# Attention and FP4 feed-forward on one core: another opening of the kernel, and other places for what VectorE and GpSimd do

## The chip, the cores and the metric

The kernel runs on one core of a Trainium2 chip. The metric is the device time of one execution in microseconds (us). The engines are TensorE (PE, its weight loads PEld), VectorE (DVE), ScalarE (ACT), GpSimd (POOL) and SyncE (SP), which here only issues DMAs. They run their own programs and meet at semaphores.

## The reference

`x` is (2, 1024, 256) in float32. What is computed, cut to what matters:

```python
x1 = layernorm(x * s1)                       # s1, s2: halves of cond (2, 512)
q = einsum(x1, q_weight) * q_dc              # *_dc: rsqrt(sum(weight^2 * style^2) + 1e-8)
k = einsum(x1, k_weight) * k_dc              # 16 heads of 16 channels
v = einsum(x1, v_weight) * v_dc * s2
attn = softmax(q @ k.T / 4)                  # per batch and head, 1024 x 1024
y = einsum(attn @ v, w_weight) * w_dc + einsum(v, u_weight) * u_dc
out = x + einsum(mxfp4(y), mxfp4(ffn_weight)) + bias
```

`mxfp4` scales blocks of 32 by powers of two and rounds to 4-bit values.

## The kernel before, in words

The attention works on four pairs r (batch, half of the channels), each with 8 heads. A pair has two groups a of four heads, and each group two halves of 512 queries, which gives chunks of 8 steps, one for each 128 keys: 16 chunks, 128 steps g. In iteration g of its loop (from -2 on, `LAG` is 2) TensorE issues `scores(g + 2)` (L1137, four products), then a job of `spare_at[g]` if there is one, and then `weighted_v(g)` (L1155, eight passes). ScalarE takes the exponentials of the scores (L611), two instructions a step. At the end of a chunk (g = 7, 15, 23, ...) VectorE normalises the weighted sums in `normalise`; its transpose out of the bank (L811) frees that bank for the next chunk.

The spare jobs are the projections and transposes that later pairs and the output need. They all use one bank, so one starts only after VectorE has emptied the one before (`empty_spare`, semaphore `spare_free`). The order of all work is written out by hand in `order` (opening), `spare_at` (loop) and in the `if g == ...` lines of VectorE.

For the accuracy of the scores each of q and k is split into a high and a low part (`parts`: high by L560 or L866, low by L708). The parts of a head are then interleaved over partitions in `q_stack` and `k_stack`: 4 DMAs of 128 KB for each of q and k and each of two tiles jp, 16 for a group (`load_stacks`, `load_tile`, L299). TensorE's `wait_tile` stands before a group's first scores. The squares of the high parts give the lengths of q and k (`norm` jobs), from which `choose_path` sets a flag for a general path with row maxima, which isn't taken here.

Opening: x of batch 0 comes in two halves, is styled by VectorE and GpSimd, normalised, transposed (`xT`), projected (`qk`), split, and stacked by DMAs of SyncE, ScalarE and GpSimd. During these DMAs TensorE projects the four pairs of v tiles of batch 0 and ScalarE copies them. In the loop GpSimd styles x of batch 1, squares, copies v to `v_cur` (`stage_v`) and adds the bias to x (`add_bias`). VectorE takes the sums of squares (L683) and the rest of the demodulation (`remaining_demodulation`, g=15) and the second normalisation (g=0 and g=16).

SyncE's program has one order. Its part around the second pair is this, the same in both kernels:

```python
            sp.wait_ge(demod_done, 4)
            with nc.allow_non_contiguous_dma("four values a partition"):
                for b in range(B):
                    sp.dma_start(demod_dram[b].rearrange("m c p -> p (m c)"), demod[:, 2, demod_cols(b, (3, 4))]).then_inc(demod_stored, 16)
            load_stacks(1, 0)
            sp.wait_ge(demod_stored, 16 * B)
```

`demod_done` reaches 4 at the end of `remaining_demodulation`.

Of the kernel before, what the change touches and what calls it, by code (L numbers as in the profile page):

```python
# [23 lines left out]
SAFE_SCORE = 64.0  # L24

# [13 lines left out]
def adaln_ffn_program(nc, x, cond, q_weight, k_weight, v_weight, w_weight, u_weight,  # L39
# [10 lines left out]
    QH = S // BANK  # L50
    NB = H // QUANT_BLOCK
# [31 lines left out]
    def last_step(r, a):  # L83
# [5 lines left out]
    order = [("wT", 0), ("wT", 1), ("xT", 0, 0, 0), ("xT", 0, 1, 0), ("qk", 0, 0, 0), ("qk", 0, 1, 0), ("wT", 2),  # L89
             ("xT", 0, 0, 1), ("xT", 0, 1, 1), ("qk", 0, 0, 1), ("qk", 0, 1, 1)]  # L90
    order += [("v", 0, 0), ("v", 0, 1), ("norm", 0), ("v", 0, 2), ("v", 0, 3)]
    job = {name: n for n, name in enumerate(order)}
    holder = {n % BANKS: n for n in range(len(order))}


    spare_at = {5: ("xT", 1, 0, 0), 6: ("xT", 1, 1, 0), 8: ("qk", 1, 0, 0), 10: ("qk", 1, 0, 1), 13: ("qk", 1, 1, 0), 15: ("qk", 1, 1, 1),
                20: ("norm", 1), 21: ("xT", 1, 0, 1), 22: ("xT", 1, 1, 1), 25: ("wT", 3), 27: ("wT", 4), 29: ("v", 1, 0),
                32: ("v", 1, 1), 34: ("v", 1, 2), 36: ("v", 1, 3), 38: ("qk", 2, 0, 0), 40: ("qk", 2, 0, 1), 43: ("qk", 2, 1, 0),
                45: ("qk", 2, 1, 1), 48: ("norm", 2), 50: ("skip", 0), 53: ("skip", 1), 64: ("ffnT",),
# [15 lines left out]
    with ctx:  # L115
# [44 lines left out]
        squares = sb("squares", [P, 2, S], BF16)  # L160
        pv_T = sb("pv_T", [P, BANK], F32)
# [17 lines left out]
        safe = sb("safe", [P // G, 2, P // G], F32)  # L179
# [20 lines left out]
        x_loaded = [sem(f"x_loaded{i}") for i in range(2)]  # L200
# [4 lines left out]
        x1_styled = sem("x1_styled")  # L205
# [13 lines left out]
        squared = sem("squared")  # L219
# [3 lines left out]
        first_k_loaded = sem("first_k_loaded")  # L223
# [39 lines left out]
        def free_bank(pe, n):  # L263
            if n >= BANKS:
                pe.wait_ge(evacuated[n % BANKS], n // BANKS)

        def wait_evacuated(engine, n):
            engine.wait_ge(evacuated[n % BANKS], n // BANKS + 1)
# [7 lines left out]
        def squares_by(r):  # L276
            return 2 * QH + 2 * r

# [15 lines left out]
        def load_tile(engine, m, a, jp, loaded=None):  # L294
            loaded = loaded or stack_loaded[a][jp]
            heads = slice((a * JP + jp) * TILES * D, (a * JP + jp + 1) * TILES * D)
            stack, which = ((q_stack, Q_PART), (k_stack, K_PART))[m]
            for s in range(SEG):
                engine.dma_start(stack[s:P:SEG, a, jp, :].bitcast(F32),  # L299
                                 parts[heads, m, which[s], :].bitcast(F32)).then_inc(loaded, 16)  # L300

        def wait_tile(engine, r, a, jp):
            others = SEG if (a, jp) == (0, 1) else 0
            engine.wait_ge(stack_loaded[a][jp], 16 * ((r + 1) * STACK_DMAS - others))
            if others:
                engine.wait_ge(first_k_loaded, 16 * SEG)

        def wait_first_parts(engine, m):
            for half in range(QH):
                wait_evacuated(engine, job["qk", 0, m, half])  # L310
# [5 lines left out]
        def _(sp):  # L316
            def load_styles(b):
                sp.dma_start(styles[:, b, :], cond[b:b + 1, :].partition_broadcast(P)).then_inc(styles_loaded[b], 16)

            load_styles(0)  # L320
            for i in range(2):
                half = slice(i * KT // 2, (i + 1) * KT // 2)
                sp.dma_start(x0[:, half, :], x[0].rearrange("(p k) h -> p k h", k=KT)[:, half, :]).then_inc(x_loaded[i], 16)
            for m, w in enumerate((q_weight, k_weight)):
                sp.dma_start(qk_raw[:, m, :, :], w.rearrange("(c p) i -> p c i", p=P)).then_inc(qk_w_loaded, 16)
            for m, w in enumerate((v_weight, w_weight, u_weight)):
                sp.dma_start(vwu_raw[:, m, :, :], w.rearrange("(c p) i -> p c i", p=P)).then_inc(vwu_loaded, 16)
            load_styles(1)
# [12 lines left out]
            def load_stacks(r, a):  # L341
# [3 lines left out]
                for jp in range(JP):  # L345
                    for m in range(2):
                        load_tile(sp, m, a, jp)
# [40 lines left out]

            for m in range(2):
                wait_first_parts(sp, m)  # L390
                load_tile(sp, m, 0, 0)
# [47 lines left out]
        def _(pool):  # L439
# [19 lines left out]
            pool.wait_ge(x_loaded[1], 16)  # L459
# [3 lines left out]
            wait_first_parts(pool, 1)  # L463
            load_tile(pool, 1, 0, 1, first_k_loaded)
            pool.wait_ge(styles_loaded[1], 16)
            pool.wait_ge(x1_loaded, 16)
            for k in range(0, KT, 2):
                nc.gpsimd.tensor_tensor(x1[:, k:k + 2, :], x1[:, k:k + 2, :],
                                        styles[:, 1, 0:H].unsqueeze(1).to_broadcast([P, 2, H]), ALU.mult).then_inc(x1_styled, 1)
            pool.wait_ge(v_room, 1)  # L470

            def stage_v(r, a):
                if r == 0:
                    wait_evacuated(pool, job["v", 0, KT // 2 - 1])
                else:
                    pool.wait_ge(pv_done, last_step(r - 1, a) + 1)
                    if r >= C:
                        wait_spare(pool, ("v", 1, KT // 2 - 1))
# [3 lines left out]

            def square(r):
# [732 lines left out]
```

## Time and profile before

| | us |
|---|---|
| median of 3 runs | 374.79 (374.32 to 375.76) |
| the profiled execution's own time | 375.95 |
| its span | 374.2 |
| TensorE busy | 328.6 (88%) |
| ScalarE busy | 258.6 (69%) |
| VectorE busy | 189.7 (51%) |
| GpSimd busy | 55.4 (15%) |

The span runs from the first to the last instruction of the profiled execution; 1.75 us of its own time lie around it. Times in the rows are counted from the start of the span.

### The profile page before, as it was taken

Reading aid. Unit: us, or ns where it says so; the run is one execution under the profiler, and the core shown is the slowest. Engines: PE = TensorE matmul, PEld = TensorE weight load, DVE = VectorE, ACT = ScalarE, POOL = GpSimd, SP = SyncE. Lnnn points to the kernel's source line nnn. Section 1 sums busy time; section 2 is a strip of 40 time slices with the busy share of each in tenths; the row PEclk is TensorE's granted clock in tenths of the full one; section 3 lists DMA queues with packets and bytes.
Section 4 is the critical chain, followed back from the end, with each engine's and each line's share of the span. In section 5 each row is a group of like instructions: output and inputs, shape, how many; then the busy total and the mean of one; then the engine's idle time right before and its main releaser. Section 6 shows DMA issues by size and latency. Waiting matters only on the chain.

```text
span 374.2 us, 5297 instructions
## 1 busy us (share of the span) xinstructions
PE 328.6 (88%) x1984; PEld 130.2 (35%) x1984; DVE 189.7 (51%) x465; ACT 258.6 (69%) x296; POOL 55.4 (15%) x54
## 2 busy tenths in 40 slices
PE   0599299999289999999998999998999999999944
PEld 0446123232023443323322422343344332443632
DVE  1848822849846322426285273344454543345493
ACT  2546289688449876878899586887678799687200
POOL 4206300107000000220400022200202200022020
PEclk9999669999779999999999999999999999999976
DMA  7706862000670540017307100270047010001002
GB/s 220 243 0 123 197 155 92 1 2 2 42 228 14 134 92 2 0 39 188 115 0 192 37 14 2 67 188 2 15 101 172 17 56 2 0 16 42 2 0 85
DMA packets 15541, 27.10 MB, mean 72 GB/s; under 512 B 7696, under 2 KB 9360, under 8 KB 15120
## 3 DMA queue, kind: packets, MB, share of 16 engines
q1 hardware_dynamic: 15120, 25.58, 26.9%
q10 hardware_dynamic: 192, 0.52, 0.8%
q0 software_dynamic: 192, 0.52, 0.7%
q8 instruction: 20, 0.33, 0.4%
q14 instruction: 17, 0.14, 0.1%
HBM read 6.96 MB, written 2.10 MB: 24 GB/s over the span
## 4 chain that ended last, share of the span: by engine, by line
PE 74%; DVE 14%; ACT 4%; SPq 3%; DMA 3%; issue 2%; DVEq 0%; ACTq 0%
PE ps L1155 31%; PE ps L1137 20%; PE ps L964 8%; PE ps L1000 4%; PE ps L1004 3%; SPq L299 3%; PE ps L1013 3%; DVE pv_scaled L821 2%; PE ps L982 2%; ACT probs L611 2%; DMA probs<-in_x_dram 2%; DVE pv_T L811 1%; PE ps L956 1%; PE ps L990 1%; DMA k_stack<-parts 1%
## 5 line engine op out<-in xcount | busy, mean ns | idle before, releaser
L611 ACT ACTIVATE probs<-ps 128x1024 f32<-128x1024 f32 x256 | 239.5, 1051 | 70.7 <-PE ps L1137 70.5
L1155 PE MATMUL ps<-probs,v_cur 128*32 128x512 f32 x1024 | 138.7, 615 | 4.1 <-DVE pv_T L811 3.8
L1137 PE MATMUL ps<-q_stack,k_stack 64*128 64x512 f32 x512 | 98.4, 460 | 7.6 <-DMA k_stack<-parts 7.1
L1137 PEld LDWEIGHTS ps<-q_stack,k_stack 64*128 64x128 f32 x512 | 41.2, 189 | 119.5 <-ACT probs L611 89.9
L1155 PEld LDWEIGHTS ps<-probs,v_cur 128*32 128x32 f32 x1024 | 20.5, 108 | 52.8 <-issue 38.1
L964 PE MATMUL ps<-xn_T,wqk_T 128*128 128x512 f32 x64 | 34.0, 663 | 1.7 <-ACT xn_T L547 1.7
L821 DVE TENSOR_TENSOR pv_scaled<-pv_T,pv_inverse 32x256 f32<-32x256 f32 x64 | 33.9, 529 | 1.2
L811 DVE STREAM_TRANSPOSE pv_T<-ps 128x512 f32<-128x512 f32 x16 | 11.4, 715 | 44.8 <-PE ps L1155 44.8
L492 POOL TENSOR_TENSOR squares<-parts 128x1024 bf16<-128x1024 f32 x6 | 11.4, 1895 | 92.6 <-DVE parts L866 92.6
L503 POOL TENSOR_TENSOR late<-ffn_tmp 128x512 f32<-128x512 f32 x7 | 8.9, 1275 | 106.2 <-DVE ffn_tmp L753 106.2
L866 DVE TENSOR_SCALAR parts<-ps,demod 128x512 fp32r<-128x512 f32 x12 | 8.9, 742 | 30.7 <-PE ps L964 28.3
L757 DVE TENSOR_REDUCE small<-ps 128x16 f32<-128x512 f32 x8 | 5.5, 686 | 37.1 <-PE ps L1004 37.1
L1000 PE MATMUL ps<-w_skip,xn_T 128*128 128x256 f32 x64 | 17.3, 400 | 1.5 <-DVE ffn_w L894 1.5
L964 PEld LDWEIGHTS ps<-xn_T,wqk_T 128*128 128x128 f32 x64 | 12.1, 206 | 16.8 <-issue 16.8
L1004 PE MATMUL ps<-ww_T,attn_T 128*128 128x256 f32 x64 | 16.0, 381 | 0.0
L683 DVE CUSTOM_DVE_ANT_0 attn_T<-attn_T,ww_T 128x256 f32<-128x256 f32 x20 | 15.7, 784 | 0.5
L1013 PE MATMUL ps<-ffn_w,late 128*128 128x256 bf16 x96 | 14.4, 310 | 1.4 <-ACT late L620 1.4
L479 POOL COPY v_cur<-v_sb 128x512 f32<-128x512 f32 x8 | 5.2, 659 | 68.3 <-PE ps L1155 68.3
L982 PE MATMUL ps<-wv_T,xn_T 128*128 128x256 f32 x64 | 15.3, 387 | 0.0
L708 DVE SCALAR_TENSOR_TENSOR parts<-ps,demod,parts 128x512 fp32r<-128x512 f32 x16 | 11.9, 751 | 6.0 <-ACT parts L560 5.5
L620 ACT ACTIVATE late<-ps 128x512 bf16<-128x512 bf16 x2 | 1.2, 597 | 18.5 <-PE ps L1188 18.5
L1000 PEld LDWEIGHTS ps<-w_skip,xn_T 128*128 128x128 f32 x64 | 11.1, 189 | 7.6 <-issue 4.7
(118 smaller groups left out, 218.3 us busy)
## 6 DMA issues: line engine op xcount, KB each, us to landing
q_stack<-parts SPq DMA_DIRECT2D x60, 128.0 KB, 2.8
k_stack<-parts SPq DMA_DIRECT2D x60, 128.0 KB, 3.0
x_res<-in_x_dram SPq DMA_DIRECT2D x3, 1024.0 KB, 5.0
out_dram<-late SPq DMA_DIRECT2D x8, 256.0 KB, 2.6
probs<-in_x_dram SPq DMA_DIRECT2D x2, 512.0 KB, 6.8
styles<-in_cond_dram SPq DMA_DIRECT2D x2, 256.0 KB, 5.8
q_stack<-parts ACTq DMA_DIRECT2D x4, 128.0 KB, 5.2
k_stack<-parts POOLq DMA_DIRECT2D x4, 128.0 KB, 5.8
```

The lines of the kernel that those rows point to most:

```text
L611: nc.scalar.activation(probs[:, at:at + 2 * BANK], ps[:, bank:bank + 2, :].rearrange("p a n -> p (a n)"), ACT.Exp, scale=SCALE).then_inc(e ...
L683: ins = nc.vector.tensor_tensor_reduce(sum_out, w_sq[:, m, c, :], style_sq[:, b, s * H:(s + 1) * H], 1.0, DEMOD_EPS, ALU.mult, ALU.add, de ...
L708: return nc.vector.scalar_tensor_tensor(parts[:, m, 1, sl], bank, demod_col(m, r % C, r // C), parts[:, m, 0, sl].bitcast(F32), ALU.mult, ...
L811: nc.vector.transpose(pv_T[:], ps[:, PV_BANK, :]).then_inc(pv_read, 1)
L821: ins = nc.vector.tensor_tensor(scaled[to:to + HEAD_W, :, (j % 2) * D:(j % 2 + 1) * D], by_block[rows, :, 0:D], pv_inverse[rows, :].unsque ...
L964: ins = nc.tensor.matmul(bank, wqk_T[:, m, kc, c * P:(c + 1) * P], xn_T[:, kc, at:at + BANK], start=(kc == 0), stop=(kc == C - 1))
L982: ins = nc.tensor.matmul(bank[:, t * H:(t + 1) * H], xn_T[:, kc, at:at + P], wv_T[:, kc, :], start=(kc == 0), stop=(kc == C - 1))
L1000: ins = nc.tensor.matmul(o, xn_T[:, c, at:at + P], w_skip[:, b, c, :], start=(c == 0), stop=False)
L1004: ins = nc.tensor.matmul(o, attn_T[:, b * C + c, k * P:(k + 1) * P], ww_T[:, b, c, :], start=False, stop=(c == C - 1))
L1013: ins = nc.tensor.matmul(bank[:, t * H:(t + 1) * H], e_qT[:, u % 2, (t * C + c) * P:(t * C + c + 1) * P], ffn_w3[:, i, c, :], start=(i == ...
L1137: ins = nc.tensor.matmul(ps[:, 2 * (i % S_BUFS) + tile, :], k_stack[rows, a, h, kt * P:(kt + 1) * P], q_stack[rows, a, h, qh * BANK:(qh + ...
L1155: ins = nc.tensor.matmul(ps[j * HEAD_W:(j + 1) * HEAD_W, PV_BANK, :], v_cur[:, a, kt, j, :], probs[:, at:at + BANK], start=(kt == 0), stop ...
```

## The change

The opening: TensorE begins with 28 transposes of the identity. Batch 0 of x comes in a quarter, a quarter and a half, and VectorE styles the first two one by one; the q and k weights are issued by ScalarE's queue. The sums for q and k stand ahead of the second half's root and scaling. For the first 512 queries and keys of the first group TensorE interleaves the parts itself, by products with a 0/1 matrix `select` that VectorE builds, and ScalarE copies them into the stacks; the other 512 still come by DMA, issued by SyncE alone. ScalarE's high parts of the first halves stand ahead of its copies of the second x halves.

Between steps: the four `v` jobs of batch 0 leave the opening for g = -2, -1, 1 and 3. VectorE empties them into `v_cur` and `v_sb`. Other jobs of `spare_at` move, `v` 1,2 and 1,3 to 57 and 60. On VectorE `empty_spare` now also runs for g < 0.

VectorE in place of GpSimd: it styles x of batch 1 (g=0 and g=9) and takes the squares, each behind the evacuation of a `qk` job. Its second normalisation is at g=1 and g=19, the sums at g=10 to 26, `remaining_demodulation` at g=28. GpSimd keeps `stage_v` from pair 1 on, the bias and the last step of the quantisation.

```diff
+    order = [(("wT", 0), 0), (("wT", 1), 1), (("xT", 0, 0), 2), (("xT", 1, 0), 3), (("qk", 0, 0), 4), (("qk", 1, 0), 5), (("wT", 2), 6),
+             (("xT", 0, 1), 7), (("xT", 1, 1), 0), (("qk", 0, 1), 2), (("qk", 1, 1), 3),
+             (("norm", 0), 4), (("stack", 1, 0), 1), (("stack", 0, 0), 0), (("norm", 1), 5), (("stack", 1, 1), 6), (("stack", 0, 1), 7)]
...
-    spare_at = {5: ("xT", 1, 0, 0), 6: ("xT", 1, 1, 0), 8: ("qk", 1, 0, 0), 10: ("qk", 1, 0, 1), 13: ("qk", 1, 1, 0), 15: ("qk", 1, 1, 1),
-                20: ("norm", 1), 21: ("xT", 1, 0, 1), 22: ("xT", 1, 1, 1), 25: ("wT", 3), 27: ("wT", 4), 29: ("v", 1, 0),
-                32: ("v", 1, 1), 34: ("v", 1, 2), 36: ("v", 1, 3), 38: ("qk", 2, 0, 0), 40: ("qk", 2, 0, 1), 43: ("qk", 2, 1, 0),
+    spare_at = {-2: ("v", 0, 0), -1: ("v", 0, 1), 1: ("v", 0, 2), 3: ("v", 0, 3),
+                7: ("xT", 1, 0, 0), 8: ("xT", 1, 1, 0), 12: ("qk", 1, 0, 0), 14: ("qk", 1, 0, 1), 17: ("qk", 1, 1, 0), 19: ("qk", 1, 1, 1),
+                21: ("norm", 1), 24: ("xT", 1, 0, 1), 25: ("xT", 1, 1, 1), 27: ("v", 1, 0), 29: ("v", 1, 1),
+                35: ("wT", 3), 37: ("wT", 4), 39: ("qk", 2, 0, 0), 41: ("qk", 2, 0, 1), 43: ("qk", 2, 1, 0),
+                45: ("qk", 2, 1, 1), 48: ("norm", 2), 50: ("skip", 0), 53: ("skip", 1), 57: ("v", 1, 2), 60: ("v", 1, 3), 64: ("ffnT",),
...
-            for m in range(2):
-                wait_first_parts(sp, m)
-                load_tile(sp, m, 0, 0)
+            for m in (1, 0):
+                for i in range(2):
+                    wait_first_parts(sp, i)
+                for jp in range(JP):
+                    load_tile(sp, m, 0, jp, other_half[m], slice(BANK, S))
             load_stacks(0, 1)
...
+            def first_stack(m, jp):
+                stack, name = (q_stack, k_stack)[m], ("stack", m, jp)
+                act.wait_ge(job_done, job[name] + 1)
+                nc.scalar.activation(stack[:, 0, jp, 0:BANK], bank_of(name), ACT.Copy).then_inc(first_half, 1)
...
+            def norm_second_batch(tiles):
+
+                step(norm_statistics(1, x1, tiles))
+                step(norm_variance(1, tiles))
+                step(rsqrt(ln, slice(KT + tiles[0], KT + tiles[-1] + 1)))
+                norm_apply(1, x1, tiles)
...
+            def square(m, half):
+                sl = slice(half * BANK, (half + 1) * BANK)
+                high = parts[:, m, 0, sl].bitcast(F32)
+                nc.vector.tensor_tensor(squares[:, m, sl], high, high, ALU.mult).then_inc(squared, 1)
...
+                    if b == 0:
+
+                        dve.wait_ge(v_room, 1)
+                        by_head = bank.rearrange("p (k c a j d) -> p c a k j d", k=2, c=C, a=HALVES, j=G)
+                        for a in range(HALVES):
+                            ins = nc.vector.tensor_copy(v_cur[:, a, 2 * i:2 * i + 2, :, 0:D], by_head[:, 0, a])
+                        ins.then_inc(v_first, 1)
+                        nc.vector.tensor_copy(v_sb[:, 1, 2 * i:2 * i + 2, :],
+                                              bank.rearrange("p (k c o) -> p c k o", k=2, c=C)[:, 1]).then_inc(spare_free, 1)
+                        return
...
+                if g == 15:
+                    square_sums(1, (0, 1))
+                if g == 17:
+                    square_sums(1, (2,))
+                if g == 19:
+                    norm_second_batch(other_tiles)
+                if g == 26:
                     square_sums(1, (3, 4))
-                if g == 15:
+                if g == 28:
                     remaining_demodulation()
-                if g == 16:
-                    layer_norm(1, x1, list(range(KT // 2, KT)))
...
+            def stack_rows(bank, m, jp):
+
+                rows = slice(jp * TILES * D, (jp + 1) * TILES * D)
+                for part in range(2):
+                    ins = nc.tensor.matmul(bank, select[rows, m, part, :], parts[rows, m, part, 0:BANK], start=(part == 0), stop=(part == 1))
+                return ins
+
+            def warm_up(bank, count):
+
+                for i in range(count):
+                    nc.tensor.transpose(bank[:, (i % 4) * P:(i % 4 + 1) * P], ident[:], ident[:])
```

## Rows read from the trace of the kernel before

**Rows 1.** Waits of TensorE: us in total, times, longest.

```profile
PE ps L956 <- DVE norms L730: 8.6, 1, 8.6
PE ps L1137 <- DMA k_stack<-parts: 7.1, 1, 7.1
```

**Rows 2.** Chain that ended last, in order of time: start, us, what.

```profile
54.27 1.00 PE ps L1155 x8
...
57.59 1.00 PE ps L1155 x8
...
65.47 1.91 PE ps L964 x4
...
122.00 1.92 PE ps L982 x8
```

**Rows 3.** Timeline: start, us, engine, line, operation, out<-in [idle before <-releaser].

```profile
7.70 1.29 DVE L694 TENSOR_TENSOR probs<-probs,styles 128x512 f32<-128x512 f32 x2 [7.70 <-DMA probs<-in_x_dram]
...
12.97 1.38 DVE L674 TENSOR_SCALAR probs<-probs,mean_var,ln 128x256 f32<-128x256 f32 x4
...
17.16 6.57 PE L964 MATMUL ps<-xn_T,wqk_T 128*128 128x512 f32 x8 [0.78 <-ACT xn_T L547]
...
25.92 3.67 PE L964 MATMUL ps<-xn_T,wqk_T 128*128 128x512 f32 x8 [0.88 <-ACT xn_T L547]
...
33.97 1.28 ACT L592 ACT_TABLE_LOAD   x1 [2.62 <-issue]
...
44.07 1.65 PE L1137 MATMUL ps<-q_stack,k_stack 64*128 64x512 f32 x6 [7.05 <-DMA k_stack<-parts]
...
84.66 1.06 PE L1155 MATMUL ps<-probs,v_cur 128*32 128x512 f32 x8
```

**Rows 4.** Stretches: us, busy us of each engine, granted clock, DMA share, GB/s.

```profile
52.00:54.00 2.00, 2.00 (x12) 0.42 (x4) 0.00 (x0) 1.17 (x2) 0.00 (x0) 0.57 0.63 152
95.60:104.20 8.60, 0.01 (x2) 0.00 (x0) 7.74 (x38) 2.19 (x3) 0.00 (x0) 0.64 0.66 46
104.20:108.20 4.00, 3.94 (x16) 1.42 (x16) 2.12 (x12) 0.19 (x1) 0.00 (x0) 0.50 0.78 185
```

**Rows 5.** Groups by form: count, busy us, mean ns, idle before.

```profile
L611 ACT ACTIVATE probs<-ps 128x1024 f32<-128x1024 f32 x256 | 239.5, 1051 | 70.7 <-PE ps L1137 70.5
...
L708 DVE SCALAR_TENSOR_TENSOR parts<-ps,demod,parts 128x512 fp32r<-128x512 f32 x16 | 11.9, 751 | 6.0 <-ACT parts L560 5.5
...
L753 DVE TENSOR_TENSOR ffn_tmp<-ffn_tmp 128x512 f32<-128x512 f32 x9 | 6.2, 693 | 0.3
...
L560 ACT ACTIVATE parts<-ps,demod 128x512 fp32r<-128x512 f32 x4 | 2.7, 701 | 0.6 <-PE ps L964 0.6
```

**Rows 6.** Timeline of VectorE and POOL between 88 and 106.

```profile
88.21 4.76 POOL L498 TENSOR_TENSOR x_res<-x_res,bias_bc 128x2048 f32<-128x2048 f32 x1
88.53 5.14 DVE L821 TENSOR_TENSOR pv_scaled<-pv_T,pv_inverse 32x256 f32<-32x256 f32 x2
...
97.38 1.40 DVE L658 BATCH_NORM_STATS2 bn<-x_res 128x6 f32<-128x256 f32 x4
...
102.22 1.38 DVE L674 TENSOR_SCALAR x_res<-x_res,mean_var,ln 128x256 f32<-128x256 f32 x4
...
105.86 0.14 DVE L741 TENSOR_SCALAR flag<-head_norms 1x1 int32<-1x1 f32 x1
```

**Rows 7.** SyncE's queue: its wait; DMA issues of L299 from 98 and 107.

```profile
SPq L400 <- DVE demod L726: 43.0, 1, 43.0
...
L299 SPq DMA_DIRECT2D k_stack<-parts x4: 594/596/601, 101.0 to 102.9; - x4
DMA to landing us min/median/max: 6.3/7.1/8.0
...
L299 SPq DMA_DIRECT2D k_stack<-parts x3: 596/596/599, 106.7 to 108.0; - x3
DMA to landing us min/median/max: 3.8/3.9/3.9
```

## What the change was predicted to do

> **What bounds the kernel now.** I read the page first: its first part has TensorE busy 328.6 of 374.2 us, ScalarE 258.6, so the time is TensorE's work plus the stretches in which it stands or runs at half clock. The waits of TensorE, longest first, give two stretches that this change touches [rows 1]: 7.1 us at the first scores, on stack DMAs, and 8.6 us inside the loop, on VectorE. The chain in order of time then gives the prices on TensorE: a plain step takes 1.66 us (two from 54.27 to 57.59), a projection of q or k 1.91, a pair of v tiles 1.92 [rows 2]. I write T(g) for the end of step g's weighted sum: T(4) is 58.59, T(29) 124.92 [rows 2], T(15) 85.72. The first scores start at S = 44.07 (both [rows 3]). Both long waits are followed by half clock (granted 0.50): the second ends at 104.26 and full clock is back at 108.2; after S it is back only in the stretch 52 to 54 [rows 4].
>
> **Opening: S moves from 44.07 to 35.2, -8.9 us.** Before, the first normalised half of x ends at 14.35 [rows 3]. In the change styling starts on a quarter, so 0.65 us of styling (half of 1.29) and two of four statistics leave the path behind the last x piece; against that the q and k weights now flow beside x. I take 13.6 (13.2 to 14.3). The stripes of `select` cost VectorE one memset and 16 small copies, 3 us if one takes a little more than the 0.14 of the smallest instruction [rows 6]; VectorE otherwise idles until 7.70 [rows 3], so they are hidden. The sums for q and k move ahead of the second half's root, so demodulation is done at 20.9.
>
> The 28 warm-up transposes fill TensorE's idle time up to the weights, but then TensorE has 8 transposes and stands some 4 us until 13.6. In this trace a standstill from 95.6 brought 0.50 by 98.1 (mean 0.64 over 8.6 us [rows 4]). The projections of the first half took 6.57 us at the start and 3.67 for the second half later [rows 3]; I take a clock that comes back midway: end at 22.3. The Trainium skill (TensorE: Matmul & The Clock Gate, Part 1) says the throttled clock is the default and activity alone releases it; by that rule the warm-up is lost and S stays 35.2, where a clock kept through the standstill would make it 32.4, a rival below.
>
> From there: the third weight and second half of x on TensorE 1.7 (24.0), ScalarE's two high parts and two copies end at 25.95, the second projections at 3.67 end at 29.8, ScalarE's last square and high part 1.35 (31.15; 0.70 a high part [rows 5]), table load and Tanh 1.5 [rows 3] (32.7), four stack copies at 0.6 (35.1). The selections on TensorE (8 passes) end near 32 and the path flag near 33: hidden. S = 35.2; with a warm clock throughout 32.4; 37 if x lands a microsecond late and the clock stays low.
>
> **First steps, -3.0.** Before, S to T(4) is 14.5 us, of which five steps and two more scores are 9.6; 4.9 is half clock and waits. After, the same with four v jobs (counted next) has 0.7 of waits on VectorE's three copies per job (about 1.0), and half clock again if the 3 us idle before S suffices for a drop: I give that half, 1.25. Ends: -4.2 and -1.7.
>
> **Work brought into the loop, +6.8.** The four v jobs of batch 0 ran in the shadow of the stack DMAs; now they stand in TensorE's stream: 4 x 1.92 = +7.7. The two v jobs moved to g=57 and 60 fall where ScalarE's 1.87 us a step (239.5 / 256 x 2 [rows 5]) binds, which gives 1.7 back; VectorE is in the weight's quantisation then, so the second waits 0.7. Net -0.9 (-1.7 to 0).
>
> **Between T(15) and T(29), -2.2.** Before this took 39.2 us, of which 28.2 is work (14 steps, lengths 0.4, two x turns and two weight turns at 0.66, one v) and 11.0 waits and half clock, the 8.6 among them. The cause is a pile on VectorE: POOL's bias addition of 4.76 us holds `pv_scaled` for 5.14 [rows 6], then come demodulation and the second normalisation. In the change the bias addition follows the same event (T(15)), so the collision stays: the normalisation of chunk 1 again takes about 8.2. Then two sums pairs 1.9 and the first projection's two parts 1.5 make 11.6 from T(15), when TensorE wants the bank at +7.7: 3.9 us. Counted from the end of qk(1,1,1): VectorE's evacuation with its square 2.2 (0.75 + 0.75 + 0.69 [rows 5]), `norm_second_batch` 6.2 (97.38 to 103.60), `longest` and `choose_path` 2.4 (to 106.00 [rows 6]), transpose 0.72 = 11.5, where TensorE wants the bank at +9.7; that is 0.4, 1.7 and then 1.7 for the second x turn. With 0.2 at T(15) and 0.9 for a possible clock drop, 8.8 us in place of 11.0. Ends: -5 and +2.
>
> **A wait that the change makes: +13.9.** `remaining_demodulation` moves from g=15 to g=28, but SyncE's program is unchanged there: it waits for `demod_done` 4, stores, and only then calls `load_stacks(1, 0)`. That this order binds is visible: SyncE's queue stood 43.0 us there on L726 [rows 7]. Those stacks are read by scores(32), issued in iteration 30. VectorE reaches g=28 after emptying v(1,0) of g=27, so demodulation ends at T(27)-1.0+0.7+3.05 = T(27)+2.75. Before, it ended at 97.4 (the next operation starts at 97.38); the eighth stack DMA, issued at 102.9, landed 6.3 later at 109.2, and the sixteenth, issued 108.0, at 111.9 [rows 7]: +11.8 and +14.5. TensorE stands before scores(32) at T(29) = T(27)+5.2 (two steps and v(1,1)); its second half can start at T(27)+17.2. That is 12.0 less the 0.4 of the first scores: 11.6. Behind it wait the weighted sum of step 30, ScalarE and everything after. The clock falls as it did after 95.6: another 2.3 (before: 4.0 us at 0.50 [rows 4]). Bound below: stacks landing 2.8 after issue, as elsewhere in the loop, 3 less; above +15.
>
> **Squares on VectorE, +2.0.** One square of 0.69 [rows 5] behind each evacuation replaces POOL's 1.9. It is hidden except where a chunk ends: at g=39 qk(2,0,0) now comes ahead of the transpose of `ps` and step 40 waits 1.3; at g=71 0.7.
>
> **Sum:** -8.9 - 3.0 + 6.8 - 2.2 + 13.9 + 2.0 = +8.6. The profiled run took 375.95 us for its span of 374.2; with +8.6 it would be 384.6 (span 382.8). It is 1.2 above the median of the runs shown, 374.79, so I predict **383.4 us**. The tail from 343 on is untouched.
>
> **Rivals.**
> Forecast as above, 0.48: its own range 380 to 388.
> The clock holds through the opening, 0.18. Activity before the standstills carries it over both: S = 32.4 and no half clock after it, 383.4 - 2.8 - 1.2 = 379.4 (375.5 to 381). Against it: 0.50 within 8.6 idle us; for it: both standstills are only 3 to 4 us.
> No wait at step 30, on the other side, 0.16: SyncE's loads of the next stacks come in time and only the savings stay, 383.4 - 13.9 = 369.5 (367 to 373). It decides as soon as that wait with its clock is under 5.3 us, that is if the sixteenth load lands no more than some 3.5 us after T(29). Against it speaks the 43.0 us row and the unchanged order; for it, that I infer VectorE's place at g=28 from order alone.
> VectorE is the bound from g=15 to 25, 0.13: if every VectorE operation of that stretch queues up behind the bias addition and TensorE falls to half clock for all of it, 4 more: 387.4 (385 to 391).
> The selections bring nothing, 0.05: if x lands late under the weights' traffic and ScalarE's serial tail reaches 39, S gains only 5: 387.3.
>
> **How the numbers follow.** A run of this kernel tells apart about 0.5%, 1.9 us. The range 374.5 to 389 leaves out the no-wait case and the ends of the third and fourth, 0.2. Faster: 0.14 of the no-wait case and 0.01 of the clock case, 0.15. Same: 0.02 and 0.06, 0.08. Slower: 0.77.
>
> **What would show it.** First scores at 34 to 36 in the timeline; L964's first eight near 6 us, not 3.7. TensorE's wait on `k_stack` or `q_stack` DMAs near 11 us, shortly after T(29), with 0.50 behind it; the 8.6 on L730 gone, but three or four waits of 0.4 to 3.9 on VectorE's emptying of the bank. SyncE's wait on the demodulation up from 43 us to some 60. No 1.9 us POOL squares. I am wrong first if the stack loads of pair 1 stand ahead of T(29), then if S is under 32.

## The result, and the profile after

The changed kernel takes 388.06 us (median of 4 runs, 386.73 to 389.58), the kernel before 374.56 (4 runs, 374.04 to 375.76): a ratio of 1.0345, 95% interval 1.0314 to 1.0375. It is 13.5 us slower; 383.4 was forecast, in a range of 374.5 to 389 (380 to 388 for the forecast's own case). The span grew from 374.2 to 387.8 us, so the two traces differ by 13.6, the medians by nearly the same.

The page of the changed kernel, its span, the busy shares and the first groups of part 5:

```profile
span 387.8 us, 5408 instructions
...
PE 336.5 (87%) x2020; PEld 134.6 (35%) x2020; DVE 200.7 (52%) x509; ACT 258.4 (67%) x292; POOL 35.1 (9%) x38
...
L607 ACT ACTIVATE probs<-ps 128x1024 f32<-128x1024 f32 x256 | 240.3, 1045 | 85.6 <-PE ps L1231 85.3
L1249 PE MATMUL ps<-probs,v_cur 128*32 128x512 f32 x1024 | 140.6, 623 | 6.8 <-DVE pv_T L849 6.5
L1231 PE MATMUL ps<-q_stack,k_stack 64*128 64x512 f32 x512 | 97.3, 457 | 14.4 <-DMA k_stack<-parts 12.0
```

L1231 is now the line of the scores, L1249 that of the weighted sums, L1026 the projections of q and k, L1054 those of v, L1018 the transposes of x. The scores still wait for stack DMAs, and for longer: 12.0 us where [rows 1] had 7.1. TensorE's waits, in the columns of [rows 1]:

```profile
PE ps L1231 <- DMA k_stack<-parts: 12.0, 2, 9.1
PE ps L1249 <- DVE pv_T L849: 6.5, 9, 1.9
PE ps L1018 <- DVE probs L668: 5.6, 1, 5.6
...
PE ps L1026 <- DVE parts L733: 3.1, 1, 3.1
...
PE ps L1018 <- DVE xn_T L908: 1.8, 1, 1.8
...
PE ps L1054 <- DVE v_sb L933: 1.3, 1, 1.3
```

The 8.6 us wait on VectorE's norms is gone. In its place stand waits of 3.1, 1.8 and 1.3 us on VectorE's emptying of the bank. The DMA wait has changed its place. TensorE's timeline shows where:

```profile
2.38 4.89 PE L1047 MATMUL ps<-ident 128*128 128x128 f32 x28 [2.38 <-POOL ident_bf L469]
8.38 1.09 PE L1012 MATMUL ps<-ident,probs 128*128 128x128 f32 x8 [1.11 <-DMA probs<-in_L_cond_k_weight_dram]
15.04 1.97 PE L1018 MATMUL ps<-ident,probs 128*128 128x128 f32 x8 [5.57 <-DVE probs L668]
17.79 6.16 PE L1026 MATMUL ps<-xn_T,wqk_T 128*128 128x512 f32 x8 [0.78 <-ACT xn_T L543]
...
36.29 1.10 PE L1231 MATMUL ps<-q_stack,k_stack 64*128 64x512 f32 x4 [2.44 <-ACT q_stack L559]
...
120.06 1.06 PE L1249 MATMUL ps<-probs,v_cur 128*32 128x512 f32 x8
130.22 0.80 PE L1231 MATMUL ps<-q_stack,k_stack 64*128 64x512 f32 x2 [9.10 <-DMA k_stack<-parts]
133.90 0.80 PE L1231 MATMUL ps<-q_stack,k_stack 64*128 64x512 f32 x2 [2.88 <-DMA k_stack<-parts]
134.62 1.93 PE L1249 MATMUL ps<-probs,v_cur 128*32 128x512 f32 x8
136.48 1.22 PE L1231 MATMUL ps<-q_stack,k_stack 64*128 64x512 f32 x4
137.63 1.64 PE L1249 MATMUL ps<-probs,v_cur 128*32 128x512 f32 x8
```

Read it from the top. The warm-up transposes end at 7.3 and those of the weights at 9.5; then TensorE stands 5.6 us, and the first work on x runs at half clock (1.97 for eight transposes; later they take 1.04). First scores come at 36.29, where [rows 3] had 44.07: 7.8 us won. Step 29 ends at 121.12 (120.06 + 1.06; 124.92 before), so of that lead 3.8 us is left. Then comes the wait, and the weighted sum of step 30 ends at 136.55. The steps behind the wait run at half clock (1.93 and 1.64 instead of 1.06). From there on the changed kernel is never ahead again.

SyncE's queue stands longer at its wait for the demodulation, 58.4 us where [rows 7] had 43.0. Behind it come the store and then sixteen stack DMAs, issued from 119.8 on:

```profile
SPq L418 <- DVE demod L758: 58.4, 1, 58.4
...
L418 SPq DMA_DIRECT2D demod_dram<-demod x2: 391/444/497, 118.8 to 119.2; - x2
...
DMA to landing us min/median/max: 8.1/8.5/8.8
...
119.82 2.42 SPq L318 DMA_DIRECT2D q_stack<-parts  x4
122.28 2.79 SPq L318 DMA_DIRECT2D k_stack<-parts  x4
125.12 2.50 SPq L318 DMA_DIRECT2D q_stack<-parts  x4
127.66 2.52 SPq L318 DMA_DIRECT2D k_stack<-parts  x4
```

Between VectorE's end of demodulation (118.7) and the first scores of pair 1 (130.22) thus lie a store of four values a partition, and behind it eight loads; the other eight end the second piece of the wait (133.90).

A ledger by sections shows where 13.6 us come from. The ends of sections are starts of the results' transpose (`pv_T`) at a chunk's end, or T(g) as in the prediction.

| section | change | forecast |
|---|---|---|
| to first scores | -7.8 | -8.9 |
| first scores to T(4) | +4.8 | +4.7 |
| T(4) to T(15) | -3.7 | -3.8 |
| T(15) to T(29) | +2.9 | +2.2 |
| T(29) to end of step 31 | +14.9 | +13.9 |
| end of step 31 to 55 | -3.1 | -3.1 |
| end of step 55 to 63 | +4.4 | +2.8 |
| end of step 63 to 95 | +2.2 | +0.7 |
| the rest | -0.9 | 0 |

The forecast column sorts the prediction's terms into these sections; for the moved projections it counts work out where it stood before and in where it stands now.

### The profile page after: what moved, and what is told of

Same layout as the page of the kernel before. It is cut to its first block, busy times and chain, and to the rows that moved or that the text cites. A ratio compares the mean times of both kernels' runs of the same rounds, so it can differ in the third digit from the quotient of the medians.

```text
span 387.8 us, 5408 instructions
## 1 busy us (share of the span) xinstructions
PE 336.5 (87%) x2020; PEld 134.6 (35%) x2020; DVE 200.7 (52%) x509; ACT 258.4 (67%) x292; POOL 35.1 (9%) x38
## 4 chain that ended last, share of the span: by engine, by line
PE 68%; DVE 19%; DMA 3%; ACT 3%; SPq 3%; issue 3%; DVEq 0%; ACTq 0%
PE ps L1249 27%; PE ps L1231 17%; PE ps L1026 8%; PE ps L1072 4%; PE ps L1054 3%; PE ps L1076 3%; DVE pv_scaled L859 3%; SPq L318 2%; PE ps L1085 2%; DVE pv_T L849 2%; DMA probs<-in_x_dram 2%; ACT probs L607 1%; DMA k_stack<-parts 1%; PE ps L1062 1%; PE ps L1018 1%
## 5 line engine op out<-in xcount | busy, mean ns | idle before, releaser
L1249 PE MATMUL ps<-probs,v_cur 128*32 128x512 f32 x1024 | 140.6, 623 | 6.8 <-DVE pv_T L849 6.5
L1231 PE MATMUL ps<-q_stack,k_stack 64*128 64x512 f32 x512 | 97.3, 457 | 14.4 <-DMA k_stack<-parts 12.0
L1231 PEld LDWEIGHTS ps<-q_stack,k_stack 64*128 64x128 f32 x512 | 40.4, 188 | 126.4 <-ACT probs L607 83.7
L1249 PEld LDWEIGHTS ps<-probs,v_cur 128*32 128x32 f32 x1024 | 20.6, 109 | 57.3 <-issue 37.2
L1026 PE MATMUL ps<-xn_T,wqk_T 128*128 128x512 f32 x64 | 34.4, 668 | 6.0 <-DVE parts L733 3.1
L486 POOL COPY v_cur<-v_sb 128x512 f32<-128x512 f32 x6 | 3.7, 611 | 227.6 <-PE ps L1249 160.3
L902 DVE TENSOR_SCALAR parts<-ps,demod 128x512 fp32r<-128x512 f32 x12 | 9.0, 751 | 26.8 <-PE ps L1026 26.8
L1026 PEld LDWEIGHTS ps<-xn_T,wqk_T 128*128 128x128 f32 x64 | 11.9, 204 | 21.0 <-issue 17.4
L1054 PE MATMUL ps<-wv_T,xn_T 128*128 128x256 f32 x64 | 17.2, 415 | 1.6 <-DVE v_sb L933 1.3
L1054 PEld LDWEIGHTS ps<-wv_T,xn_T 128*128 128x128 f32 x64 | 12.4, 204 | 6.3 <-issue 2.4
L1085 PE MATMUL ps<-ffn_w,late 128*128 128x256 bf16 x96 | 13.1, 291 | 1.4 <-ACT late L616 1.4
L1076 PEld LDWEIGHTS ps<-ww_T,attn_T 128*128 128x128 f32 x64 | 12.1, 190 | 2.0 <-DVE attn_T L863 0.4
```

Of the source, the lines that this page charges most:

```text
L902: nc.vector.tensor_scalar(parts[:, m, 0, sl], bank, demod_col(m, r % C, r // C), None, ALU.mult).then_inc(hi_made, 1)
L1026: ins = nc.tensor.matmul(bank, wqk_T[:, m, kc, c * P:(c + 1) * P], xn_T[:, kc, at:at + BANK], start=(kc == 0), stop=(kc == C - 1))
L1054: ins = nc.tensor.matmul(bank[:, t * H:(t + 1) * H], xn_T[:, kc, at:at + P], wv_T[:, kc, :], start=(kc == 0), stop=(kc == C - 1))
L1076: ins = nc.tensor.matmul(o, attn_T[:, b * C + c, k * P:(k + 1) * P], ww_T[:, b, c, :], start=False, stop=(c == C - 1))
L1085: ins = nc.tensor.matmul(bank[:, t * H:(t + 1) * H], e_qT[:, u % 2, (t * C + c) * P:(t * C + c + 1) * P], ffn_w3[:, i, c, :], start=(i == ...
L1231: ins = nc.tensor.matmul(ps[:, 2 * (i % S_BUFS) + tile, :], k_stack[rows, a, h, kt * P:(kt + 1) * P], q_stack[rows, a, h, qh * BANK:(qh + ...
```

## Experiments

All twelve runs lie beside runs of the kernel before on the same chip; ratios are against these. "Gains" are differences of medians. The runs were made in three groups, in which the kernel before itself took 373.9, 375.2 and 375.0 us, so a gain between groups carries about 1 us of that.

**The order on SyncE's queue.** The stack loads of pair 1 go ahead of the wait:

```
+            load_stacks(1, 0)
             sp.wait_ge(demod_done, 4)
 ...
-            load_stacks(1, 0)
             sp.wait_ge(demod_stored, 16 * B)
```

> The changed kernel with one line moved: SyncE loads the stacks of pair 1's first group ahead of its wait on the demodulation, not behind it. Theory (the wait at step 30 is SyncE's order): the 12.0 us of waiting on k_stack DMAs go, and the half clock behind them (about 2), so 388.1 - 14 = 374 (372 to 376). Rival (VectorE sets the pace from g=15 to 29, the DMA wait only shows it): TensorE waits for something else there and less than 5 us come back, 383 or more.

It took 379.82 us, ratio 1.0144 (1.0102 to 1.0187). That is neither of the two values: 8 us are back, 6 less than the theory asks. The stack loads are issued from 94.2 on, and TensorE has no wait on them. But VectorE's timeline shows two other waits, SyncE's, under it, where the second comes from, and TensorE's what it costs:

```profile
132.10 1.66 DVE L918 SCALAR_TENSOR_TENSOR ww_T<-ps,demod,late 128x256 f32<-128x256 f32 x4 [5.75 <-DMA late<-demod_dram]
...
142.23 0.75 DVE L902 TENSOR_SCALAR parts<-ps,demod 128x512 fp32r<-128x512 f32 x1 [6.06 <-DMA k_stack<-parts]
```

```profile
117.13 0.95 SPq L419 DMA_DIRECT2D demod_dram<-demod  x2
126.64 0.33 SPq L421 DMA_DIRECT2D late<-demod_dram  x1
127.72 2.42 SPq L318 DMA_DIRECT2D q_stack<-parts  x4
...
137.20 2.52 SPq L318 DMA_DIRECT2D k_stack<-parts  x4
```

```profile
145.05 1.94 PE L1249 MATMUL ps<-probs,v_cur 128*32 128x512 f32 x8 [3.69 <-DVE pv_T L849]
146.91 1.22 PE L1231 MATMUL ps<-q_stack,k_stack 64*128 64x512 f32 x4
148.07 3.04 PE L1026 MATMUL ps<-xn_T,wqk_T 128*128 128x512 f32 x4
```

L918 scales the w weight by rows of demodulation values that are read back from the store. Its wait of 5.75 us costs TensorE only 1.1 (at 133.81), and VectorE is idle again soon after it. The chain that holds TensorE goes on along SyncE's queue: the demodulation ends at 117.1, the store lands 9.0 us after its issue, and only behind it are the rows loaded and the sixteen stack loads of the pair's second group issued, from 127.7 to 139.7. The last lands at 142.1. Until then VectorE may not write the next pair's projection over `parts`, which these loads read (`wait_tile` in `empty_spare`). So L902 waits 6.06 us, the transpose behind it is late, and at the end of step 39 TensorE waits 3.69 us and then runs at half clock. One cause, two chains on one queue: once the first group's loads are out of its way, the second group's bind.

**The demodulation two steps earlier.** Only its place moves, from step 28 to step 26; SyncE's order stays:

```
                 if g == 26:
                     square_sums(1, (3, 4))
-                if g == 28:
                     remaining_demodulation()
```

> The changed kernel with the rest of the demodulation at g=26, right behind the last sums, instead of g=28. Theory: VectorE then ends it about 4.9 us earlier (113.8 in place of 118.7), the stack loads start as much earlier, the wait shrinks from 12.0 to about 7 and the time to 383.2 (382 to 384.5): one for one. Rival (the wait hangs on the DMA queue or on the scratch of pair 0, not on the demodulation): no change, 388.

383.29 us, ratio 1.0246 (1.0207 to 1.0285), as expected. VectorE ends the demodulation at 114.7 instead of 118.7, TensorE's wait on `k_stack` falls from 12.0 to 6.2 and ends at 128.94 instead of 133.90. The end of the demodulation thus sets the stacks' landing nearly one to one.

**Both together.** 

> The kernel with the stack loads of pair 1 ahead of SyncE's wait, and now the rest of the demodulation at step 26 as well. Theory, that the 5.7 us which the stack loads alone did not give back are the same chain one link later (VectorE stood 5.75 us in the w weight's evacuation for the rows of demodulation values, which landed at 132.1, so the transpose of the results at the end of step 39 was late, TensorE waited 3.7 us and ran the next 6 us at half clock): demodulation is done about 5 us earlier, the rows land near 127.5, VectorE's wait there falls to 1 or 2 us, TensorE's 3.7 us wait is gone or under 1, and the time is 374 us (373 to 376). Rival, that two loads of stacks and the store on one queue are what makes the rows late, whatever the demodulation does: the rows land after 130 still and the time is 378 or more.

374.8 us, ratio 0.9991 (0.9971 to 1.0011; 10 runs). The time is the theory's, and the rival's 378 falls. The rows are loaded at 124.2, land 5.5 us later at 129.7, and VectorE's emptying at 132.14 waits for TensorE, no longer for the rows. The expectation blamed these rows for the rest; the link that counts, by the rows above, is that the second group's loads now land by 139.3, before VectorE needs `parts` at 141.27. TensorE's wait at the end of step 39 is 1.19 us, at full clock behind it. The two repairs give back 13.3 us, against the forecast 13.9 for the one wait of step 30. Nothing else was touched, so this is the price of the late demodulation, and without it the change is worth nothing: 374.8 against 375.16.

**GpSimd's bias addition.** On top of both repairs:

```
             stage_v(1, 0)
-            add_bias(0)
             stage_v(1, 1)
+            add_bias(0)
```

> The same as the kernel with both repairs, and GpSimd's bias addition for the first batch behind the copy of the next values, so that it starts at the end of step 31 and not of step 15. Theory, that the addition of 4.6 us holds VectorE's scaling of the first results and so all the emptyings after it: the scaling at the end of step 15 takes 1.7 us and not 5.75, TensorE's waits of 3.1 at 89.9 and 1.3 at 103.9 go, and from step 15 to step 27 some 4 us are gained; at the end of step 31 the scaling is held in turn, which costs TensorE at most 1 us since little is queued there. 371 us against 374 or so. Rival, that TensorE's waits there come from VectorE's own work (lengths, normalisation), not from the shared hold: under 1 us gained.

370.76 us, ratio 0.9891 (0.9855 to 0.9927): 4.0 us, as expected. In the changed kernel VectorE's scaling stands beside the addition, and here the same operation without it and, later, with it:

```profile
79.72 4.56 POOL L494 TENSOR_TENSOR x_res<-x_res,bias_bc 128x2048 f32<-128x2048 f32 x1
```

```profile
80.10 5.75 DVE L859 TENSOR_TENSOR pv_scaled<-pv_T,pv_inverse 32x256 f32<-32x256 f32 x4
```

```profile
80.23 1.70 DVE L859 TENSOR_TENSOR pv_scaled<-pv_T,pv_inverse 32x256 f32<-32x256 f32 x4
...
120.18 5.73 DVE L859 TENSOR_TENSOR pv_scaled<-pv_T,pv_inverse 32x256 f32<-32x256 f32 x4
```

The first two fences are of the changed kernel (its whole addition, its scaling), the third of this one. The hold did not vanish. It moved to the end of step 31, where nothing that TensorE needs is queued behind VectorE: there it costs nothing visible (from the end of step 31 to that of 39 both kernels take 17.80 us). The 3.1 us wait of TensorE at 89.9 is gone. In the traces the stretch from the end of step 15 to that of 31 is 6.6 us shorter, 1.6 of it by half clock near 110 us that this trace does not have; 2.4 are lost again in two late stretches that hold the same code (see the terms that nobody could forecast). So the traces speak for 4 us or more. The Trainium skill (SBUF — State Buffer, SBUF: two separate sides) says that VectorE and GpSimd share one pair of ports as an exclusive lock, and that the one that comes later is blocked until the other's whole instruction is over. These rows agree: 4.05 us more, for a GpSimd operation of which 4.18 us were left.

**Half of the first batch's value projections.**

```
-                    for kc in range(C):
+                    for kc in range(C if b else 1):
 ...
-                                               start=(kc == 0), stop=(kc == C - 1))
+                                               start=(kc == 0), stop=(kc == (C if b else 1) - 1))
```

This kernel leaves out half of the sum over the channels.

> The same as the kernel with both repairs, and each of the four value projections of the first batch leaves out the second half of its channels (the values of the first batch are wrong; the copies and all else stay). Theory, that the moved projections count on TensorE in full: four times 0.96 us less, with a little more where half clock doubles the first, 4 to 4.8 us faster, 370 us. Rival, that the first steps are bound by the exponentials or by VectorE's copies of values: 1 us or less.

369.87 us against 374.8 with both repairs: 4.9. The transpose of the first chunk starts at 57.78 instead of 61.23, 3.45 earlier, though the first scores of this trace came 1.27 later (36.63 against 35.36); counted from the first scores, the chunk is 4.7 us shorter. The four projections take 2.08, 1.21, 1.13 and 1.13 us instead of 3.78, 2.02, 1.99 and 1.99. The rest of the difference is half clock that one trace has and the other has not (1.6 near 108 us for this one, 1.5 after step 87 against it). The projections count in full on TensorE; the rival falls.

**Projections one step later.**

```
-  39: ("qk", 2, 0, 0), 41: ("qk", 2, 0, 1), 43: ("qk", 2, 1, 0),  45: ("qk", 2, 1, 1)
+  40: ("qk", 2, 0, 0), 42: ("qk", 2, 0, 1), 44: ("qk", 2, 1, 0),  46: ("qk", 2, 1, 1)
-  71: ("qk", 3, 0, 0), 73: ("qk", 3, 0, 1), 75: ("qk", 3, 1, 0),  77: ("qk", 3, 1, 1)
+  72: ("qk", 3, 0, 0), 74: ("qk", 3, 0, 1), 76: ("qk", 3, 1, 0),  78: ("qk", 3, 1, 1)
```

> The same as the kernel with both repairs, and the four projections of the third and of the fourth pair each one step later (40, 42, 44, 46 and 72, 74, 76, 78), so that none is emptied just ahead of a transpose of results. Theory, that the wait behind step 39 and that behind step 71 come from VectorE taking the projection and its square first: TensorE's waits for the transpose of results fall by about 1.3 and 0.7 us, 1.5 to 2 us faster. Rival, that the order at the chunk's end does not matter, because VectorE is late there for other reasons: within 0.5 us of the kernel with both repairs.

371.89 us, ratio 0.9907 (0.9871 to 0.9942), 2.9 us against both repairs. TensorE's waits on `pv_T` fall from 6.2 in nine to 3.8 in seven. The size is that of the forecast's term (+2.0). In the traces the gain stands where it should, 2.4 us from the end of step 31 to that of 79, but the spans differ by 0.6 only: this trace is the slowest of its four runs, and elsewhere the clock went against it.

**Without the warm-up, and with the standstill filled.** Two runs of the changed kernel, with `WARM_UP = 0`, and with 36 transposes more:

```
             for name, _ in order:
+                if name == ("xT", 0, 0):
+                    warm_up(ps[:, 2, :], 36)
                 early_job(name)
```

> The changed kernel without the 28 transposes at its start (WARM_UP = 0). Theory (the granted clock that they bring is lost in the 5.6 us standstill before the first x transposes): only the weight transposes run at half clock, hidden; 388 (within 1). Rival (part of the warmth carries over): the first projections take longer than their 6.16 us and the time rises by up to 2.5.

> The changed kernel with 36 further transposes of the identity behind the weight transposes, so that TensorE works on until the first x is ready. Theory: the clock stays full, the x transposes take 1.0 in place of 2.0 and the first projections some 3.7 in place of 6.2; the first scores come about 2.9 earlier (33.4 in place of 36.3) and the time falls to 385.3 (384 to 387). Rival (the opening is bound by VectorE and ScalarE, not by TensorE's clock): 388.

Without it 389.58 us (ratio 1.0424, 1.0385 to 1.0464), 1.5 above the changed kernel by the medians, 3 by the ratios, so the measurement leaves the size open between the theory and its rival. The traces do not settle it. The weights are transposed in 1.94 us instead of 1.09, the first projections take 6.60 us, the first scores come at 37.01, and the first chunk's transpose starts at 62.07. But the ten traces of kernels that have this opening with its 28 transposes show 5.25 to 6.74, 35.18 to 36.95 and 60.95 to 62.00 for the last three. That the warm-up brings anything is not shown.

With the bridge 385.85 us (1.0321, 1.0287 to 1.0355), as expected, but the first scores come at 34.73 and not at 33.4. The first projections are at full clock at last; the standstill after them gives the half clock back to the second ones:

```profile
16.77 3.67 PE L1026 MATMUL ps<-xn_T,wqk_T 128*128 128x512 f32 x8 [0.83 <-ACT xn_T L543]
...
24.18 5.37 PE L1026 MATMUL ps<-xn_T,wqk_T 128*128 128x512 f32 x8 [2.15 <-ACT xn_T L543]
```

**All repairs, and then three bridges.** The stack loads, the demodulation, the bias addition and the later projections together; then with transposes in all three standstills:

> The changed kernel with all four repairs of order: stack loads of pair 1 ahead of SyncE's wait, the rest of the demodulation at step 26, the bias addition behind the next values, the projections of pairs 2 and 3 a step later. Theory, that their gains stand side by side on TensorE's path: 374.8 less 4.0 (bias) less 2.4 (a step later) is 368.4 (367 to 370), that is 1.6 to 2% faster than the kernel before, and the wait for k_stack stays away. Rival, that they share one wait: 370.5 or more.

367.88 us, ratio 0.9831 (0.9806 to 0.9856): the gains stand side by side.

```
+                if name == ("xT", 0, 0):
+                    warm_up(ps[:, 2, :], 46)
+                if name == ("qk", 0, 1):
+                    warm_up(ps[:, 1, :], 16)
                 early_job(name)
+            wait_evacuated(pe, ("qk", 0, 1))
+            warm_up(ps[:, 2, :], 14)
```

> The same, with further transposes of the identity in three standstills of the opening (46 ahead of the first transposes of x, 16 ahead of the second half's projections, 14 ahead of the first scores). Theory, that the half clock of the opening comes from these standstills alone: the first projections of q and k take 3.7 us and not 6.2, the second ones 3.7 as well, first scores at 33.4 and no half clock behind them, 3 us faster than without (365 to 366.5). Rival, that VectorE and ScalarE, not TensorE, set when the first scores start: first scores after 34.7 as with one bridge, and 1.5 us or less is gained.

362.39 us, ratio 0.9673 (0.9649 to 0.9697), 12.6 us faster than the kernel before and the best version found. The stretches of its opening, in the columns of [rows 4], show full clock in each, and the last rows the first scores:

```profile
16.00:21.00 5.00, 4.17 (x14) 1.94 (x12) 4.62 (x24) 1.82 (x5) 0.00 (x0) 1.00 0.06 18
24.00:28.00 4.00, 3.60 (x9) 1.44 (x8) 1.74 (x4) 2.60 (x5) 0.00 (x0) 1.00 0.00 0
33.00:41.00 8.00, 7.32 (x40) 4.27 (x40) 2.78 (x8) 6.31 (x9) 0.00 (x0) 1.00 0.32 77
```

```profile
33.43 0.73 PE L1236 MATMUL ps<-q_stack,k_stack 64*128 64x512 f32 x4 [0.76 <-ACT q_stack L559]
34.10 1.99 PE L1053 MATMUL ps<-wv_T,xn_T 128*128 128x256 f32 x8
```

The changed kernel had 0.60 from 18 to 24 and 0.53 from 38 to 40:

```profile
18.00:24.00 6.00, 6.00 (x10) 2.49 (x11) 3.58 (x18) 0.46 (x2) 0.00 (x0) 0.60 0.00 1
...
38.00:40.00 2.00, 2.00 (x7) 1.61 (x6) 0.00 (x0) 0.93 (x2) 0.00 (x0) 0.53 0.20 43
```

First scores at 33.4 were expected and came; the median gained 5.5 where 3 were expected. By the first chunk's end (56.85 against 61.71) 4.9 of it is there, since the first value projection too runs at full clock (1.99; 3.24 us in the changed kernel, 3.78 without bridges here). The prediction cites from the Trainium skill (TensorE: Matmul & The Clock Gate, Part 1) that the clock is throttled by default and that activity releases it. These rows agree: the stretches whose standstills the transposes filled are at 1.00, where the changed kernel had 0.60 and 0.53.

**Squares on GpSimd again, and value projections early again.** Both on the version with all repairs, without bridges. In the first, `square(m, half)` leaves VectorE's emptying and GpSimd makes two squares a pair ahead of `stage_v(1, 0)`, `(2, 0)` and `(3, 0)`. In the second:

```
-  57: ("v", 1, 2), 60: ("v", 1, 3),
+  31: ("v", 1, 2), 33: ("v", 1, 3),
```

> The same as the kernel with all four repairs, but the squares of pairs 1 to 3 are made by GpSimd again, two of 1.9 us a pair, as in the kernel before, and VectorE is rid of twelve squares of 0.69. Theory, that where VectorE is not late its squares are hidden, so that their move cost nothing beyond the order at the chunk's end, repaired already: within 1 us of the kernel with all repairs. Rival, that VectorE's load between steps 15 and 25 still binds: 1.5 us faster or more; or that GpSimd's 1.9 us hold VectorE as the bias addition does: 1 us slower or more.

> The same as the kernel with all four repairs, but the last two value projections of the second batch stand at steps 31 and 33 again, where TensorE's own work sets the pace, and not at 57 and 60. Theory, that a projection there costs TensorE its 1.92 us in full and one at 57 or 60 nearly as much (the stretch from step 55 to 63 grew by 4.4 us for two): within 1 us. Rival, that the exponentials bind from 55 to 63 and hide work there, as the forecast had it: 1 to 2 us slower. If the wait of 1.3 us on VectorE's emptying of the values at step 60 counts: 1 us or more faster.

366.27 us (365.14 to 367.63) and 366.81 (366.68 to 369.16), against 367.88 (367.48 to 369.58).

The squares: 1.6 us faster, where the theory allowed 1 and the rival (VectorE's load between steps 15 and 25 still binds) asked for 1.5. The theory is not confirmed. The traces do not decide: their spans differ by 0.6 only. From the end of step 15 to that of 23 the one with GpSimd's squares is 0.6 shorter. From 63 to 71 it is 1.6 longer, since the same wait of 1.6 us is followed by half clock in it and not in the other, and from 87 to 95 it is 1.6 shorter, again by the clock. So it stays open whether VectorE's squares cost up to 1.6 us.

The value projections: the ranges overlap, and 57 and 60 bring nothing against 31 and 33; the rival, which had them 1 to 2 us slower at 31 and 33, falls. Without them the stretch from step 55 to 63 is 14.4 us (177.62 to 192.01), with them 18.8 (172.62 to 191.39).

## Why the prediction was right, point by point

The direction, the dominant term and its cause were right. The total was not close: +8.6 was forecast and +13.5 measured, and the median lies 0.06 us beyond the range that the forecast gave to its own case (380 to 388).

**Opening, -8.9 forecast, -7.8 measured.** The mechanism holds: a standstill between warm-up and work, first projections at half clock (6.16 us, forecast near 6), ScalarE's serial tail last before the scores (`q_stack` at L559 is the releaser). The mis-sized term is the end of the first normalised half: 13.6 forecast, 15.0 measured. The first quarter of x let VectorE start at 7.79, no earlier than both quarters together had (7.70 [rows 3]), and the second was not waited for, so the split saved nothing. One step of the root (L631) took 0.66 us beside GpSimd's styling, not 0.16:

```profile
7.79 0.69 DVE L673 TENSOR_TENSOR probs<-probs,styles 128x512 f32<-128x512 f32 x1 [0.59 <-DMA probs<-in_x_dram]
...
9.18 0.67 DVE L673 TENSOR_TENSOR probs<-probs,styles 128x512 f32<-128x512 f32 x1
...
12.31 0.66 DVE L631 TENSOR_TENSOR ln<-ln 128x4 f32<-128x4 f32 x1
```

A single trace is not the last word on this term: with the same opening the first scores start anywhere from 35.18 to 36.95, so the 35.2 of the forecast is reached too, by first projections of 5.25 us.

**First steps.** +4.8 with the four projections in them, against +4.7. The half clock, given half a chance, did come (0.53 from 38 to 40); the waits on VectorE were smaller (0.25 us at 41.5). v_half shows the work term.

**T(15) to T(29).** +2.9 against +2.2. The pile on VectorE stayed, as forecast: waits of 3.1, 1.3 and 1.8 us where 3.9, 1.7 and 1.7 were. The waits were thus 1.1 us shorter; what made the section longer is half clock behind two of them, 3.1 us where 0.9 had been allowed. The repair of the bias addition shows that the pile's cause was the one named, the hold of 4 us.

**The wait at step 30, +13.9 forecast.** Right in place, cause and size. TensorE waited 12.0 us in two pieces (11.6 forecast); VectorE ended the demodulation 2.9 us after T(27) (2.75 forecast). The half clock behind it lasted into step 31 and cost 2.9 where 2.3 had been allowed, so the whole came to +14.9. Shown by three runs: the loads first, the demodulation earlier, and both, which gives back 13.3. What the prediction missed is the second chain of the same cause, the second group's stack loads on the same queue: it was hidden behind the longer wait and took 5 us of what the first repair had promised. The rival that this wait does not come (369.5) is refuted; that its absence gives 374.8 and not 369.5 comes from the terms below.

**Work in the loop.** The four projections count in full. The failed step is "fall where ScalarE's 1.87 us a step ... binds, which gives 1.7 back". For two projections of 1.92 the stretch grew by 4.4 us, all their work and 0.5 more. Steps there took some 1.8 us before (14.4 for eight, start of transpose to start), and in the changed kernel they are back at 1.66, so eight steps gave back some 1.1 us and not 1.7. A wait of 1.34 for VectorE's emptying behind the weight's quantisation (0.7 forecast) took that and more.

**Squares.** +2.0 forecast; 1.2 us of wait behind step 39, and 0.6 us more in the stretch up to the end of step 71. The kernel with the projections one step later gains 2.9. With that order repaired, giving the squares back to GpSimd brought another 1.6 in the medians, whose cause is open; the term may have been somewhat too small.

**Terms that nobody could forecast.** From step 87 to 95 the changed kernel lost 1.5 us: TensorE waits 1.91 us on `pv_T` in both kernels, and in one the clock falls behind it:

```profile
275.34 1.94 PE L1249 MATMUL ps<-probs,v_cur 128*32 128x512 f32 x8 [1.91 <-DVE pv_T L849]
277.21 1.22 PE L1231 MATMUL ps<-q_stack,k_stack 64*128 64x512 f32 x4
```

In the kernel before, the same pair of operations at 262.37 took 1.06 and 0.73. The stretch has the same jobs in all fourteen traces of this document: it takes 18.8 us in five of them and 20.3 in nine. The end behind the last transpose does likewise, 24.9 us in eight and 24.0 in six, for the last twelve products take 2.74 us at half clock and 1.48 at full; the changed kernel's trace has the short one, the -0.9 of the table. Both are luck of the one trace, +0.6 of the 5.0 below.

**Rivals.** The clock did not hold through the opening (refuted by 6.16 us). VectorE as the bound in steps 15 to 25 (387.4) lies closest to the measured time, but for the wrong reason: that section grew by 2.9 and not by 6. That the selections bring nothing is refuted by first scores at 36.29. The sum was 4.7 us low: 1.1 in the opening, 0.7 in steps 15 to 29, 1.0 at step 30, 1.6 at steps 55 to 63, 1.5 by the clock at step 87, less 0.9 in the tail, make 5.0 of the span.

## What to carry to other kernels

When a producer is moved later, follow every reader of its result through the queues it shares: here the wait for what a small store carries held up sixteen large loads that had nothing to do with it, and sixteen more behind the store's landing. After such a wait is cut, look at once for the second chain of the same cause. A warm-up pays only if TensorE stays busy up to its real work: 28 transposes with a gap behind them brought nothing that the traces can show, 76 more that filled the gaps 5.5 us in the medians. And where the clock falls by chance, compare traces stretch by stretch before a difference of one span is explained.

## What the runs showed of the hardware that was not expected

A standstill of 2.15 us was enough in one run for half clock in the work behind it (24.18, 5.37 us instead of 3.67), while the stand of 2.04 us at the same place of the changed kernel left full clock (3.67), and the same 1.91 us wait late in the loop did one thing in one kernel and the other in the next. A wait of 1.59 us was enough for half clock in the kernel with all repairs (100.42, 1.94 us instead of 1.07), and not in the run with halved projections. A short standstill is thus a chance of half clock, worth 1.5 to 1.7 us here where it could be read by itself.

A store of four values a partition took 8.1 to 8.8 us from issue to landing, a stack load of 128 KB in the same queue 2.8 to 3.3 once the store was done. A small transfer was not a short one here: with no load behind it (the stack loads first) the store still took 8.2 to 9.0 us.
